# Attention and a mixture of experts in one kernel: ranks in two parts, gathers five ahead, eleven planes, another scatter order, scaling on ScalarE, another closing sum

## The edit

- The ranks are computed for experts 0 to 3 first and for 4 to 15 later, between the first index steps. The last shared product moves from GpSimd to VectorE.
- Five experts are gathered ahead instead of four (`xg` and `eo` get five slots each), eleven planes instead of ten, three of them zeroed at the start instead of two. Expert 14 is scattered before 13.
- `eo` is scaled by four activations on ScalarE instead of one operation on VectorE, but for the last expert.
- VectorE adds the planes in another rhythm, none between `hidden(n, 2)` and `hidden(n, 3)`, and they are loaded at fixed steps of the loop.
- TensorE sums three parts at the end: `hsum`, the late plane (11, 13) and the last plane (14, 15), which are loaded into the weights', gathered rows' and hidden buffers.

The diff, cut. Left out are the old ranks on TensorE and VectorE, the parts of `ranks_taken` and `ranks_first` (the old operations on a slice of experts) and the tiles and semaphores that are declared:

```diff
+    XB, OB, AHEAD, LOOKED = 5, 5, 5, 5
     assert D == P and CAP == 512 and E * 8 == P and NCH * E == 512 and NG * 2 == DIGITS + 1
 
     table = nc.dram_tensor("token_table", [TOK, ROW], F32, kind="Internal").ap()
-    SHARES = ((0, 1), (2, 3), (4, 5), (6, 7), (8, 9), (10,), (11,), (12,), (14,), (13, 15))
+    SHARES = ((0,), (1,), (2,), (3,), (4,), (5, 6), (7, 8), (9,), (10, 12), (11, 13), (14, 15))
+    LOAD_AT = (5, 6, 7, 8, 10, 12, 15, 16)
+    ORDER = tuple(range(13)) + (14, 13, 15)
     NPL = len(SHARES)
...
         PER_MAX, PER_IDX = 2, 3
+        RANKS = ((0, 4), (4, E))
+        PER_RANKS = 10
...
-        EARLY_ZEROS = 2
+        EARLY_ZEROS = 3
...
                 sp.wait_ge(scattered[n % OB], 16 * NS * (n // OB + 1))
                 for seg in range(4):
+                    t = slice(8 * seg, 8 * seg + 8)
+                    if m == LATE:
+                        sp.dma_start(late_place[seg], planes_v[m][:, t, :]).then_inc(late_loaded[seg], 16)
+                        continue
                     if m >= 2:
                         sp.wait_ge(plane_added, 4 * (m - 2) + seg + 1)
-                    t = slice(8 * seg, 8 * seg + 8)
                     sp.dma_start(arrived[k][:, t, :], planes_v[m][:, t, :]).then_inc(plane_loaded[k][seg], 16)
 
             for e in range(2, E + 1):
                     sp.wait_ge(eo_done, e - 2)
                     sp.dma_start(w_down[:, (e - 1) % 2, :], w_experts[e - 1, :, GU:]).then_inc(down_loaded[(e - 1) % 2], 16)
 
-                for m in range(NPL - 1):
-                    if e == closing(m) + 6:
+                for m, at in enumerate(LOAD_AT):
+                    if e == at:
                         load_plane(m)
-            for m in range(NPL - 1):
-                if closing(m) + 6 > E:
-                    load_plane(m)
-
-            sp.wait_ge(scattered[(E - 1) % OB], 16 * NS * (E // OB))
+            load_plane(LATE - 1)
+            sp.wait_ge(gu_hi_ready, E)
+            sp.wait_ge(gu_lo_ready, E)
+            sp.wait_ge(xg_turned, E)
+            sp.wait_ge(kept, E)
+            load_plane(LATE)
+
+            sp.wait_ge(scattered[(E - 1) % OB], 16 * NS * ((E - 1) // OB + 1))
             for i, (lo, hi) in enumerate(LAST_LOADS):
-                sp.wait_ge(plane_added, 4 * (NPL - 3) + (hi + 7) // 8)
-                sp.dma_start(arrived[(NPL - 1) % 2][:, lo:hi, :], planes_v[NPL - 1][:, lo:hi, :]).then_inc(sum_loaded[i], 16)
+                sp.dma_start(last_place[:, lo:hi, :], planes_v[NPL - 1][:, lo:hi, :]).then_inc(sum_loaded[i], 16)
...
-                if g == NG - 1:
-                    pool.wait_ge(rank_dve, 6)
+            for g in range(NG - 1):
...
                     gather(n + AHEAD)
-                scatter(n)
+                scatter(ORDER[n])
...
+            def rank_counts(p):
+                lo, hi = RANKS[p]
+                pe.wait_ge(rank_dve, PER_RANKS * p + 6)
+                for i, a in enumerate((above_sum, equal_sum)):
+                    nc.tensor.matmul(bank[6][:, (i + 2) * E + lo:(i + 2) * E + hi], before[:, :], a[:, lo:hi, 31], start=True, stop=True)
+                nc.tensor.matmul(bank[6][:, 4 * E + lo:4 * E + hi], ones16[:, :], above_sum[:, lo:hi, 31],
+                                 start=True, stop=True).then_inc(rank_pe, 1)
+
+            def rank_tables(p):
+                lo, hi = RANKS[p]
+                pe.wait_ge(rank_dve, PER_RANKS * p + 11)
+                if p == 1:
+                    pe.wait_ge(idx_step, PER_IDX * 3)
+                base_wide = chunk_base[:, lo:hi].unsqueeze(2).to_broadcast([P, hi - lo, 32])
+                for i, a in enumerate((above_sum[:, lo:hi, :], equal_taken[:, lo:hi, :], base_wide)):
+                    last = nc.tensor.matmul(bank[0][:, 32 * lo:32 * hi].rearrange("p (e j) -> p e j", j=32),
+                                            differ[:, :], a, start=i == 0, stop=i == 2)
+                last.then_inc(rank_pe, 1)
+                for i, a in enumerate((above_sum[:, lo:hi, 31], equal_taken[:, lo:hi, 31], chunk_base[:, lo:hi])):
+                    last = nc.tensor.matmul(bank[6][:, lo:hi], shift[:, :], a, start=i == 0, stop=i == 2)
+                last.then_inc(rank_pe, 1)
+
+            out_quarters(3, 2, 3)
...
+            rank_counts(0)
+            out_quarters(3, 3, 4)
+            rank_tables(0)
...
 
             look_up(0)
-            out_quarters(4, 3, 4)
+            pe.wait_ge(sh_gelu, SC * NG - 1)
+            out_quarters(4, 0, 2)
             look_up(1)
+            out_quarters(4, 2, 4)
             pe.wait_ge(sh_gelu, SC * NG)
             out_quarters(5, 0, 1)
+            rank_counts(1)
+            out_quarters(5, 1, 2)
             look_up(2)
-            out_quarters(5, 1, 2)
-            look_up(3)
             out_quarters(5, 2, 3)
-            look_up(4)
+            rank_tables(1)
             out_quarters(5, 3, 4)
             pe.wait_ge(sh_up, SC * NG)
-            out_quarters(6, 0, 4)
+            out_quarters(6, 0, 2)
+            pe.wait_ge(rank_act, 2)
+            look_up(3)
+            out_quarters(6, 2, 4)
             out_quarters(7, 0, 4)
+            look_up(4)
 
             pe.wait_ge(sh_out_copied, 5)
             turn_tokens(0)
                     turn_tokens(n + 1)
                 if n < E:
                     gate_up(n, 2)
-                if n + AHEAD + 1 < E:
-                    look_up(n + AHEAD + 1)
+                if n + LOOKED < E:
+                    look_up(n + LOOKED)
                 if n < E:
                     gate_up(n, 3)
 
             pe.wait_ge(eo_scaled, E - 1)
             pe.wait_ge(tail_scaled, NS)
...
-            def sum_before(b):
+            def sum_late(b):
                 if b % 2 == 0:
-                    pe.wait_ge(plane_added, 4 * (NPL - 2) + b // 2 + 1)
+                    pe.wait_ge(late_loaded[b // 2], 16)
+                nc.tensor.matmul(bank[b][:, :], ident[:, :], late_place[b // 2][:, b % 2 * 4:b % 2 * 4 + 4, :],
+                                 start=False, stop=False)
+
+            def sum_running(b):
+                if b % 2 == 0:
+                    pe.wait_ge(plane_added, 4 * (LATE - 1) + b // 2 + 1)
                 nc.tensor.matmul(bank[b][:, :], ident[:, :], hsum[:, 4 * b:4 * b + 4, :], start=True, stop=False)
 
+            def sum_last(b):
+                for i, (lo, hi) in enumerate(LAST_LOADS):
+                    if lo == 4 * b:
+                        pe.wait_ge(sum_loaded[i], 16)
+                nc.tensor.matmul(bank[b][:, :], ident[:, :], last_place[:, 4 * b:4 * b + 4, :],
+                                 start=False, stop=True).then_inc(summed, 1)
+
             for b in range(8):
-                sum_before(b)
-            for i, (lo, hi) in enumerate(LAST_LOADS):
-                pe.wait_ge(sum_loaded[i], 16)
-                for b in range(lo // 4, hi // 4):
-                    nc.tensor.matmul(bank[b][:, :], ident[:, :], arrived[(NPL - 1) % 2][:, 4 * b:4 * b + 4, :],
-                                     start=False, stop=True).then_inc(summed, 1)
+                sum_running(b)
+            for b in range(4):
+                sum_late(b)
+            sum_last(0)
+            for b in range(4, 8):
+                sum_late(b)
+                sum_last(b - 3)
+            for b in range(5, 8):
+                sum_last(b)
...
 
+            def scale_out(n):
+                k = n % OB
+
+                if n >= OB:
+                    act.wait_ge(scattered[k], 16 * NS * (n // OB))
+                act.wait_ge(kept, n + 1)
+                act.wait_ge(eo_done, n + 1)
+                for t in range(NS):
+                    last = nc.scalar.activation(eo[:, k, t, :], bank[6 + n % 2][:, t * D:(t + 1) * D], ACT.Copy,
+                                                scale=weight[:, n, t:t + 1])
+                last.then_inc(eo_scaled, 1)
+
...
+            keep_table(0)
+            keep_out(KEPT)
+            keep_out(KEPT + 1)
+            keep_table(1)
...
                     weights_hi(n + 1)
+                if n >= 1:
+                    scale_out(n - 1)
                 gelus(n, 1)
                 if n + 1 < E:
                     tokens_hi(n + 1)
...
+            def ranks_scan(p):
+                lo, hi = RANKS[p]
+                done = PER_RANKS * p + 2
+                ch = chunked[:, :, lo:hi].rearrange("p j e -> p e j")
+                lw = least[:, lo:hi].unsqueeze(2).to_broadcast([P, hi - lo, 32])
+                nc.vector.tensor_tensor(above[:, lo:hi, :], ch, lw, ALU.is_gt).then_inc(rank_dve, 1)
+                nc.vector.tensor_tensor(equal[:, lo:hi, :], ch, lw, ALU.is_equal).then_inc(rank_dve, 1)
                 for i, (src, dst) in enumerate(((above, above_sum), (equal, equal_sum))):
-                    dve.wait_ge(rank_dve, 3 + i)
-                    nc.vector.tensor_tensor_scan(flat(dst), flat(scan_keep), flat(src), 0.0,
+                    dve.wait_ge(rank_dve, done + 1 + i)
```

(155 more changed lines are left out.)

## The program it belongs to

```python
x = x + _layernorm(attn(_layernorm(x)))          # x: 16 x 256 x 128, batch-normalised causal attention
h = _layernorm(x).reshape(4096, 128)
scores = softmax(h @ gate_w.T).T                 # 16 experts
topk_weight, topk_idx = top_k(scores, 512)       # each expert takes its 512 best tokens
xg = h[topk_idx]
g = einsum('ecd,eid->eci', xg, Wg); u = einsum('ecd,eid->eci', xg, Wu)     # inner width 512
eo = einsum('eci,edi->ecd', gelu(g) * u, Wd) * topk_weight[..., None]
out = zeros_like(h).at[topk_idx.reshape(-1)].add(eo.reshape(-1, 128))
out = out + (gelu(h @ Sg.T) * (h @ Su.T)) @ Sd.T                          # shared expert
x = x + _layernorm(out)
```

## Baseline

| | |
|---|---|
| time, median of 3 runs | 380.84 us (379.93 to 385.92) |
| profiled execution: its time, its span | 383.92 us, 382.2 us |
| busy: PE, DVE, POOL, ACT | 311.8, 266.2, 242.5, 167.6 us |
| first gather, first gate product, last down product (start) | 158.41, 168.30, 336.31 us |
| pitch of two experts' down products where nothing is waited for | 175.31 to 184.59 us |
| 160 to 360 us: PE waits for gathered rows (DMA xg) | 9.8 us in 5 waits |
| 160 to 360 us: PE idle before down products | 9.4 us in 6 waits |

### One profiled run, no edit

How to read it: one execution, slowest core, us unless ns; L and a number is a source line. 1 busy time by engine, 2 the same in 40 slices (tenths; PEclk the granted TensorE clock), 3 DMA queues, 4 the chain that set the end, 5 groups by cost and what they waited for, 6 DMA issues and landing times.

```text
span 382.2 us, 6496 instructions
## 1 busy us (share of the span) xinstructions
PE 311.8 (82%) x1843; PEld 220.5 (58%) x1843; DVE 266.2 (70%) x832; ACT 167.6 (44%) x417; POOL 242.5 (63%) x297
## 2 busy tenths in 40 slices
PE   3997999997588998789999998989689669852930
PEld 1885878886434555667777666656356436551410
DVE  4853577675877777747676698887758629779393
ACT  1661677675257995144444443423424224100074
POOL 3426478777424552477787787877878777763185
PEclk9996999999569999699999999999999969985995
DMA  8980123332239999645455494949669485977516
GB/s 242 320 361 21 57 71 112 110 110 83 97 38 343 403 402 406 240 118 143 134 150 130 142 318 137 332 108 305 165 199 289 92 260 182 402 244 244 193 40 180
DMA packets 48622, 75.69 MB, mean 198 GB/s; under 512 B 12816, under 2 KB 32272, under 8 KB 48592
## 3 DMA queue, kind: packets, MB, share of 16 engines
q1 hardware_dynamic: 41440, 65.55, 49.7%
q0 software_dynamic: 6784, 8.92, 10.7%
q10 hardware_dynamic: 368, 0.86, 0.7%
HBM read 41.50 MB, written 29.62 MB: 186 GB/s over the span
## 4 chain that ended last, share of the span: by engine, by line
PE 39%; POOL 26%; issue 17%; DVE 9%; DMA 5%; ACT 2%; POOLq 1%; ACTq 0%; DVEq 0%
POOL ffn_plane L660 9%; POOL xg L640 8%; PE bank L989 6%; PE bank L879 4%; PE bank L904 3%; PE bank L907 3%; PE bank L965 3%; PE bank L966 3%; PE bank L967 3%; PE bank L1035 2%; DMA xg<-token_table,idx 2%; PE bank L745 2%; POOL xr L582 2%; DMA ffn_plane<-eo,place 2%; POOL xr L587 2%
## 5 line engine op out<-in xcount | busy, mean ns | idle before, releaser
L660 POOL DMA_INDIRECT ffn_plane<-eo,place x64 | 80.7, 1261 | 23.1 <-issue 18.0
L640 POOL DMA_INDIRECT xg<-token_table,idx x64 | 65.7, 1027 | 23.7 <-issue 18.0
L1196 ACT ACTIVATE gelu<-bank 128x512 f32<-128x512 f32 x64 | 38.2, 597 | 86.2 <-PE bank L967 80.7
L989 PE MATMUL bank<-w_down,hid 128*128 128x128 f32 x512 | 61.8, 280 | 9.4 <-issue 9.4
L989 PEld LDWEIGHTS bank<-w_down,hid 128*128 128x128 f32 x512 | 60.8, 196 | 13.6 <-issue 12.2
L1602 DVE TENSOR_TENSOR hid<-gelu,bank 128x512 f32<-128x512 f32 x64 | 43.6, 683 | 16.8 <-PE bank L967 16.8
L965 PE MATMUL bank<-xgT_hi,w_gu_hi 128*128 128x512 f16 x128 | 49.2, 385 | 1.6 <-DVE xgT_lo L1576 1.6
L966 PE MATMUL bank<-xgT_lo,w_gu_hi 128*128 128x512 f16 x128 | 49.1, 383 | 0.0
L967 PE MATMUL bank<-xgT_hi,w_gu_lo 128*128 128x512 f16 x128 | 49.0, 383 | 0.0
L1222 ACT ACTIVATE xn<-bank,fin_less,fin_rstd 128x128 f32<-128x128 f32 x32 | 11.7, 464 | 32.9 <-POOL fin_less L685 32.9
L1553 DVE TENSOR_TENSOR xn<-xn,xT 128x512 f32<-128x512 f32 x40 | 24.9, 686 | 0.0
(11 more groups left out here) (255 smaller groups left out, 697.7 us busy)
## 6 DMA issues: line engine op xcount, KB each, us to landing
ffn_plane<-hid SPq DMA_DIRECT2D x20, 1024.0 KB, 14.0
xT<-ffn_plane SPq DMA_DIRECT2D x20, 512.0 KB, 6.5
early<-ffn_plane SPq DMA_DIRECT2D x18, 512.0 KB, 6.6
w_gu<-in_w_experts SPq DMA_DIRECT2D x16, 512.0 KB, 7.8
w_down<-in_w_experts SPq DMA_DIRECT2D x16, 256.0 KB, 3.2
x_sb<-in_x SPq DMA_DIRECT2D x8, 256.0 KB, 5.2
xT_now<-xT SPq DMA_DIRECT2D x16, 128.0 KB, 2.0
token_table<-xr SPq DMA_DIRECT2D x16, 128.0 KB, 1.9
```

The costliest lines, as they stand in the source:

```text
L640: nc.gpsimd.indirect_dma_start(out=xg[:, k, t, :], out_offset=None, in_=table[:, :], in_offset=bass.IndirectOffsetOnAxis(ap=idx[:, n, t:t ...
L660: nc.gpsimd.indirect_dma_start(out=planes[plane_of(n)][:, :], out_offset=bass.IndirectOffsetOnAxis(ap=place[:, n, t:t + 1], axis=0), in_=e ...
L989: last = nc.tensor.matmul(made, hid[:, k, c, t * P:(t + 1) * P], w_down[:, k, c * P:(c + 1) * P], start=c == 0, stop=c == IC - 1)
L1196: nc.scalar.activation(gelu[:, c % 2, :], bank[2 + c % 2][:, :], ACT.Gelu, scale=1.0 / W_UP).then_inc(gelu_done, 1)
```

## Measured

New time over old: 0.9889, so faster.

The changed kernel takes 377.44 us, median of 6 runs (376.19 to 379.68), beside 381.45 us for the kernel before, now also of 6 runs: ratio 0.9889, 95% interval 0.985 to 0.9927. That is 4.0 us less, where 9.6 us less was forecast.

What follows compares the result with a forecast made beforehand. From the first gather on, GpSimd's queue of indirect transfers was taken to bound the kernel, more than TensorE. Savings of 4 + 2.6 + 3 = 9.6 us gave 371.2 us, expected between 362 and 378 us.

Steps and rivals of the forecast that it cites:

- earlier first gather: Before the first look-up on GpSimd: ranks of four experts instead of sixteen bring the first gather about 4 us earlier.
- cheaper scatters: In GpSimd's queue: eleven planes leave five accumulating experts instead of six, 1.63 us against 0.98 us per scatter, saving 2.6 us.
- shorter way from the last scatter to the end: At the end: closing sum some 9 us after the last scatter instead of 12.2 us, worth about 3 us.
- almost without a hole: GpSimd's queue: transfers and the short idle between them fill 158.4 to 347.2 us, first gather to last scatter.
- The rival of the forecast: Loop and end: VectorE and ScalarE stalls plus slow last scatters give the gain back, 384 us; chance of slower 0.08.
- The stall on plane six: In the loop: VectorE stalls because plane six is asked for in the pass that loads it; no separate size.
- the last accumulating scatters: At the end of GpSimd's queue: two extra accumulating scatters follow each other slowly; no separate size.

## Afterwards

### Why the prediction was right in its mechanism and wrong in its size

What was forecast: GpSimd's queue of 128 indirect transfers bounds the kernel, so an earlier first gather (4 us), cheaper scatters (2.6 us) and a shorter way from the last scatter to the end (3 us) add up to 9.6 us, 371.2 us. The measured time, 377.44 us, lay inside the range of 362 to 378 us, but the gain was less than half of the forecast.

**The bound was right for the changed kernel, and the main cause of the 4.0 us is the earlier first gather.** With the ranks of four experts computed first, the first gather starts 6.5 us after the first rank operation instead of 11.3 us, at 153.97 instead of 158.41 us: 4.4 us, where the forecast had 4 us. With the ranks put back into one part, everything else of the change kept, the kernel took 381.38 us and its ratio to the kernel before was 1.0029 (0.9993 to 1.0065): the whole measured gain hangs on this part. (The first gather then started 9.9 us after the first rank operation; the other 1.4 us come from the rest of the change.) Whether this part alone, put into the kernel before, would give 4 us was not run. It even costs TensorE something: it waits 4.0 us for the second part's scans, and its first gate product comes at 171.78 us, 3.5 us later than before. That loss does not count, since TensorE's loop is not the bound.

**What the change did for TensorE's loop was real, and the last of it brought nothing.** The waits for gathered rows (9.8 us) went, and the last down product began 14.0 us earlier (322.30 instead of 336.31 us). The forecast read the queue as full "almost without a hole" up to the last scatter. In the kernel before that is not quite so. The chain of waits that ended last leaves GpSimd with a gather at 303.11 us and runs on over TensorE's products for the last experts, VectorE's adds of planes and 8.72 us of sums on TensorE to the first closing sum at 359.42 us; the last expert's first scatter waited 2.65 us for its result:

```profile
303.11 5.79 DMA xg<-token_table,idx
...
336.31 5.45 PE bank L989 x32
...
349.88 0.69 DVE xn L1553
```

```profile
339.15 1.61 POOL L660 DMA_INDIRECT ffn_plane<-eo,place  x1 [2.65 <-DVE eo L1589]
```

So some of TensorE's 14.0 us was needed before the end could follow the queue; how much was not measured. What lies beyond brought nothing: with plane six also loaded a pass earlier the last down product began at 316.90 us, and the kernel took 377.09 us, the same. In the changed kernel GpSimd's queue is busy up to the scatter of expert 14, which waited only 1.1 us for TensorE's result, and from there experts 14, 13 and 15 take it until 340.80 us (340.57 us with the earlier plane six). Where the scatters of 13 and 15 merely overwrote, with their sums left out, the kernel took 370.59 us.

**The first mis-sized term: "4 x 0.65 = 2.6 us" of cheaper scatters.** The number of accumulating experts did fall from six to five, and their 24 transfers of 40.0 us became 20 of 34.0 us. But the 40 opening ones of 40.7 us became 44 of 46.9 us: their mean rose from 1.017 to 1.067 us, and accumulating ones from 1.67 to 1.70 us. All scatters together took 81.0 us after and 80.7 us before. The queue lasted 186.8 us after; two traces of the kernel before have 188.8 and 186.2 us, so next to nothing was saved. The step that failed is that every transfer would keep its price: four cheaper ones saved some 2.6 us, and the dearer means of the others took it back. A transfer's price depends on what VectorE does beside it: with VectorE's adds cut to 8 of 128 columns, opening scatters fell to 1.008 us and accumulating ones to 1.58 us. That the new rhythm of the adds is what made them dearer than in the kernel before is likely, but was not run: no run cut the adds of the kernel before. The Trainium skill says, in "Trainium Architecture — The Big Picture", section "What this means for kernel authors", that VectorE and GpSimd contend for one shared pair of ports, by an exclusive lock. The run agrees in direction: 6.5 us of transfer time went with the adds, while the plane loads stayed; it does not show the lock itself. Four opening scatters above 1.2 us were seen in that run too, against seven in the changed kernel; all four lie beside VectorE's splitting of weights, so the adds are not all of it.

**The second mis-sized term: 3 us behind the last scatter.** The closing did start 11.4 us earlier (348.00 instead of 359.42 us): 7.2 us behind the last scatter's end instead of 12.2 us, where the forecast had 9 us. The step that failed is that the rest would take as long as before: from the first closing sum to the end of the span it took 27.0 us instead of 22.8 us, so that 34.2 us followed the last scatter, against 35.0 us before. Four sums of the late plane stood between the closing sums, so in the later part banks became ready every 1.7 us instead of 0.87 us, and the layer norm's stages waited for them. And TensorE had sat idle for 4.9 us just before; its granted clock was 0.50 in the first 4 us of the closing, and the first closing sum took 2.07 us. With all late sums put first, which fills that wait and keeps the clock at 1.00, the kernel took 374.75 us, with 23.3 us behind the first closing sum: 2.7 of the 3 us were there and were given back by where these sums stood. With the interleaved order at full clock (the run whose last scatters overwrote) it is 25.0 us, so about half of the loss goes with the clock and half with the order.

**The rival of the forecast.** The stall on plane six did happen (5.24 us on VectorE), and the last accumulating scatters did run slowly (up to 2.10 us). The first cost nothing. The second cost some 1.5 us: the scatters of 13 and 15 took 14.0 us, and eight at 1.56 us would have taken 12.5 us.

**What stays open.** The traces differ by 7.2 us of span, the medians by 4.0 us. The profiled execution of the kernel before (383.92 us) lies 2.5 us above its median, 381.45 us, and the one after (376.89 us) 0.6 us below its own, so terms read from these two traces add up to more than was gained. The second trace of the kernel before (383.29 us) was taken on another chip, where its median was 383.39 us. What varies from run to run was not found.

### What to carry to other kernels

Where one engine's queue of transfers runs without holes from its first item to its last, only three things move the end: when it starts, what its items cost beside their neighbours, and what follows the last item. Then look how close the next engine is: here it stood 1.1 us behind, and 6.5 us cheaper transfers shortened the queue by 2.1 us only. Before adding depth to spare a faster engine its waits, work out when the last item of the slow queue can end. And when a sum is extended by one more operand, put that operand's products into the wait ahead of the last one, not between the closing ones; here that also spared TensorE the idle time after which its clock was low.

### What the runs showed of the hardware that was not expected

- An indirect scatter that overwrites mostly took 0.95 to 1.0 us on GpSimd, and in the changed kernel 1.48 to 1.50 us in six places beside VectorE's float32 adds (128x512, 0.69 us each) and 1.35 us once beside its splitting of weights; an accumulating one took 1.56 us alone and up to 2.10 us beside adds. Not every add does it: the scatter at 228.95 us, amid four adds, took 1.00 us.
- After 4.9 us without work TensorE's granted clock was 0.50 for the next 4 us, though it was busy throughout; after waits of 1.0 us in two other runs it was 1.00, after 3.3 us with the shortened adds 0.50 as well. A 128x512 float32 sum took 2.07 us at the lower level and 0.87 us at the higher one.
- The record of such a transfer is not the transfer: the last scatter's record lasted 1.56 us, and its data were there 5.25 us after its start. The Trainium skill, "Perfetto Trace Analysis", section "DMA Instruction — SWDGE (GPSIMD)", says the same: the record ends when the descriptors are made, not when the data have moved.
